# Node tiles store their Gelu outputs by row, and the experts' slots gather them by a list of tokens

### Which function is being tuned?

```python
def _L0_ffn_ref(x, W1, b1, Wg, bg, Wd, bd):      # x: (1, 3125, 256), HID = 1024, E = 8
    xf = x.reshape(-1, orig_shape[-1])
    H = jax.nn.gelu(xf @ W1 + b1, approximate=False)
    probs = jax.nn.softmax((H @ Wg + bg) / TEMP, axis=-1)
    assign = jnp.argmax(probs, axis=-1)
    out = jnp.zeros_like(xf)
    for e in range(Wd.shape[0]):
        y = H @ Wd[e] + bd[e]
        sel = (assign == e)[:, None]
        out = out + jnp.where(sel, probs[:, e:e + 1] * y, 0.0)
    return out.reshape(orig_shape)

x = x + _L0_gnn_ref(_layernorm(x, axis=-1), ...)
x = x + _L0_ffn_ref(_layernorm(x, axis=-1)[None], ...)[0]
```

### What does the change do?

Each node tile's Gelu outputs are transposed back to one node a partition (`turn_back`), copied from the bank (`hidden_rows`) and stored with the node's residual row as one row of 1280 values in `node_rows` (`store_rows`). The next tile's lift waits for that copy. After the rank part, two one-hots on VectorE and 25 accumulated matmuls turn the nodes' positions into a list of nodes and probabilities per slot. For every slot one indirect DMA gathers 128 rows of 1280 values (`read_rows`), TensorE transposes them in eight pieces, and the experts' matmuls follow. The scatter of records, the clearing of `sorted_tokens`, the second lift with its Gelu and VectorE's pass that kept the normed row go.

```diff
-        msrt = nc.dram_tensor("sorted_tokens", [(MSLOTS + 1) * L, MREC], F32, kind="Internal").ap()
+        rows = nc.dram_tensor("node_rows", [NT * L, HID + D], F32, kind="Internal").ap()
+        mr = [recs.rearrange("p t c -> p (t c)")[:, n * (HID + D):(n + 1) * (HID + D)] for n in range(4)]
...
-                    if 0 <= t - RING - 2 < PIECES_M:
-                        clear_tokens(t - RING - 2)
...
# GpSimd
-            for t in range(NT):
-                gp.indirect_dma_start(out=msrt[:, :], out_offset=bass.IndirectOffsetOnAxis(ap=mpi[:, t:t + 1], axis=0),
-                                      in_=recs[:, t, :], in_offset=None).then_inc(s["tok_out"], 16)
+            gp.wait_ge(s["rows_out"], 16 * NT)
+            for par in range(2):
+                gp.wait_ge(st_h[par], 16 * ((NT + 1 - par) // 2))
+            gp.wait_ge(s["ids_rdy"], 1)
+            def read_rows(k):
+                if k >= 4:
+                    gp.wait_ge(s["my_sb"], k + 1)
+                gp.indirect_dma_start(out=mr[k % 4], out_offset=None, in_=rows[:, :],
+                                      in_offset=bass.IndirectOffsetOnAxis(ap=row_of[:, k:k + 1], axis=0)).then_inc(ld_mr[k % 4], 16)
+            for k in range(4):
+                read_rows(k)
+            for k in range(MSURE - 4):
+                write_rows(k)
+                read_rows(k + 4)
...
# ScalarE
+            def hidden_rows(h):
+                def run(t, par):
+                    act.wait_ge(s["hr_ps"], 2 * t + h + 1)
+                    if t >= 2 and h == 0:
+                        act.wait_ge(st_h[par], 16 * (t // 2))
+                    act.activation(hr[par][:, h * HALF * L:(h + 1) * HALF * L], ps[6 + h][:, :], ACT.Copy).then_inc(s["hr_sb"], 1)
+                return run
+            def store_rows(t, par):
+                act.wait_ge(s["y_read"], t + 1 + 1)
+                act.dma_start(rows[t * L:(t + 1) * L, HID:HID + D], res[:, t, :]).then_inc(s["rows_out"], 16)
+                act.wait_ge(s["hr_sb"], 2 * t + 2 + 2)
+                act.dma_start(rows[t * L:(t + 1) * L, 0:HID], hr[par]).then_inc(st_h[par], 16)
             def fused():
-                stages((((2, squares, 0),), ((7, gathered, 0), (4, turned_h, 0), (6, gelu(0), 0)), (),
+                stages((((7, hidden_rows(0), 0), (2, squares, 0)), ((7, gathered, 0), (7, hidden_rows(1), 0), (4, turned_h, 0), (6, gelu(0), 0)),
+                                   ((7, store_rows, 0),),
                                    ((3, silu, 0), (6, gelu(1), 0), (5, turned_x, 0))))
...
             def turned_m(t, par):
-                act.wait_ge(s["mt_ps"], t + 1)
-                act.activation(ht[par], ps[par][:, 0:D].rearrange("p (k n) -> p k n", k=2), ACT.Copy).then_inc(s["mt_sb"], 1)
-            def gelu_m(t, par):
                 act.wait_ge(s["mh_ps"], t + 1)
                 act.wait_ge(s["my_ps"], t + 1)
-                gelus(2 + 2 * par, hh2[par], 0)
-                gelus(3 + 2 * par, hh2[par], HALF).then_inc(s["mh_sb"], 1)
+                for h in range(2):
+                    done = act.activation(hh2[par][:, h * HALF:(h + 1) * HALF, :].rearrange("p j n -> p (j n)"), ps[2 + 2 * par + h][:, :], ACT.Copy)
+                done.then_inc(s["mh_sb"], 1)
...
# TensorE
             def lift(h):
                 def run(t, par):
                     pe.wait_ge(s["tx_sb"], t + 1 + 2)
-                    pe.wait_ge(s["h_sb"], 2 * t + h + 1)
+                    pe.wait_ge(s["hr_sb"], 2 * t + h + 1)
...
+            def turn_back(h):
+                def run(t, par):
+                    pe.wait_ge(s["h_sb"], 2 * t + h + 1 + 2)
+                    for m in range(HALF):
+                        done = nc.tensor.transpose(ps[6 + h][:, m * L:(m + 1) * L], hh[:, h * HALF + m, :], ident[:, :])
+                    done.then_inc(s["hr_ps"], 1)
+                return run
...
-                        ((7, gate, 0), (3, n1, 0), (6, lift(0), 0), (4, turn_h, 0)),
+                        ((7, gate, 0), (7, turn_back(1), 0), (3, n1, 0), (6, lift(0), 0), (4, turn_h, 0)),
                         ((0, sums(1), 0), (4, n2, 0), (7, logits, 0)),
-                        ((6, lift(1), 0), (5, turn_x, 0))))
+                        ((6, lift(1), 0), (6, turn_back(0), 0), (5, turn_x, 0))))
...
+            pe.wait_ge(s["vals_rdy"], 1)
+            for t in range(NT):
+                if t % STEP == 0:
+                    pe.wait_ge(s["hot_rdy"], t // STEP + 1)
+                done = nc.tensor.matmul(ps[5][:, 0:2 * MSLOTS], row_hot[:, t, :], slot_vals[:, t, :, :].rearrange("p v k -> p (v k)"),
+                                        start=(t == 0), stop=(t == NT - 1))
+            done.then_inc(s["list_ps"], 1)
             def turn_m(i, j):
                 par, t = j % 2, i * 4 + j
                 pe.wait_ge(ld_mr[j % 4], (i + j // 4) * 16 + 16)
-                pe.wait_ge(s["mt_sb"], t + 1)
-                turn(mr[j % 4], par).then_inc(s["mt_ps"], 1)
-
-            def lift_m(i, j):
-                par, t = j % 2, i * 4 + j
-                pe.wait_ge(s["mt_sb"], t + 1 + 2)
                 pe.wait_ge(s["mh_sb"], t + 1)
-                hidden(ps[2 + 2 * par], ht[par], 0)
-                hidden(ps[3 + 2 * par], ht[par], HALF).then_inc(s["mh_ps"], 1)
+                for m in range(HID // L):
+                    done = nc.tensor.transpose(ps[2 + 2 * par + m // HALF][:, m % HALF * L:(m % HALF + 1) * L],
+                                               mr[j % 4][:, m * L:(m + 1) * L], ident[:, :])
+                done.then_inc(s["mh_ps"], 1)
...
             turn_m(0, 0)
-            lift_m(0, 0)
             turn_m(0, 1)
             with pe.Fori(0, MSURE // 4 - 1) as i:
                 for j in range(4):
-                    lift_m(i, j + 1)
+                    expert(i, j)
                     turn_m(i, j + 2)
-                    expert(i, j)
...
# VectorE
-                    dve.tensor_scalar(hid[:, bass.ds(t, 1), :].rearrange("p a d -> p (a d)"), row, mv2[:, 1, 0:1], r2[:, 1:2],
-                                      ALU.subtract, ALU.mult).then_inc(s["hid_v"], 1)
-                    dve.wait_ge(s["hid_v"], t + 1)
...
+            dve.tensor_scalar(slot_i[:, :], mpi[:, :], L.bit_length() - 1, None, ALU.logical_shift_right)
+            dve.tensor_scalar(row_i[:, :], mpi[:, :], L - 1, None, ALU.bitwise_and).then_inc(v, 1)
+            dve.wait_ge(v, own())
+            for t0 in range(0, NT, STEP):
+                t1 = min(t0 + STEP, NT)
+                dve.tensor_tensor(row_hot[:, t0:t1, :], row_i[:, t0:t1].unsqueeze(2).broadcast_to([L, t1 - t0, L]),
+                                  keysf[:, 0:L].unsqueeze(1).broadcast_to([L, t1 - t0, L]), ALU.is_equal).then_inc(s["hot_rdy"], 1)
+                if t0 == 0:
...
+            dve.wait_ge(s["list_ps"], 1)
+            dve.tensor_copy(slot_prob[:, :], ps[5][:, MSLOTS:2 * MSLOTS])
+            dve.tensor_scalar(row_of[:, :], ps[5][:, 0:MSLOTS], -1.0, float(TAG), ALU.mult, ALU.add).then_inc(v, 1)
+            dve.tensor_scalar(node_of[:, :], ps[5][:, 0:MSLOTS], -1.0, float(TAG), ALU.mult, ALU.add)
```

More of the change, by code:

```diff
@@ L48 @@
 PIECES = 4
-PIECES_M = 8
 LATE = 12
@@ L54 @@
 BASE_MAX = (NT - 1) * L
-MREC = 2 * D + 2
+MREC = 2 * D
 MSLOTS = (N - NE) // L + NE
@@ L157, in gnn_moe @@
         hh = take(HID).rearrange("p (j n) -> p j n", j=HID // L)
-        mr = [take(MREC) for _ in range(4)]
+        hr = [take(HID) for _ in range(2)]
         where_at = at_node
@@ L165, in gnn_moe @@
         kcm = take(MSLOTS * NE).rearrange("p (k e) -> p k e", e=NE)
-        tix, eix, pad, mpos = (take(NT) for _ in range(4))
+        tix, eix, pad, mpos, tag, prob = (take(NT) for _ in range(6))
         cnt, slf, csl, off = (take(NE + 1) for _ in range(4))
-        kex = take(MSLOTS)
-        cni, kei, kused, mpi = (take(n).bitcast(I32) for n in (NE + 1, MSLOTS, MSLOTS, NT))
+        kex, slot_prob = take(MSLOTS), take(MSLOTS)
+        cni, kei, kused, mpi, row_i, slot_i, node_of, row_of = (take(n).bitcast(I32) for n in (NE + 1, MSLOTS, MSLOTS, NT, NT, NT, MSLOTS, MSLOTS))
+        row_hot = hid[:, :, 0:L]
+        slot_vals = hid[:, :, L:L + 2 * MSLOTS].rearrange("p t (v k) -> p t v k", v=2)
         hh2 = [hh, take(HID).rearrange("p (j n) -> p j n", j=HID // L)]
@@ L259, in gnn_moe @@
         kio = sb("kio", [L, MSLOTS])
-        oix = [sb(f"oix{n}", [L, 1], I32) for n in range(4)]
+        sl_p = [sb(f"sl_p{n}", [L, 1]) for n in range(4)]
         ps = [ctx.enter_context(nc.psum_tensor(f"bank{n}", [L, 512], F32)) for n in (0, 3, 4, 5, 6, 7)]
@@ L269, in gnn_moe @@
         sl_oh6 = [ps[7][:, W + n * TB * W:W + (n + 1) * TB * W].rearrange("p (b w) -> p b w", w=W) for n in range(2)]
-        names = """turns ld_idx ld_dsti set_v ld_w1 ld_bn2 ld_w0 ld_w ld_late dup_set zfill zfill2 zfill_m zeros_set msets consts tbl_out v
+        names = """turns ld_idx ld_dsti set_v ld_w1 ld_bn2 ld_w0 ld_w ld_late dup_set zfill zfill2 zeros_set msets consts tbl_out v
```

(91 more changed lines are left out.)

### What did one profiled run look like?

The page is one execution under the profiler, slowest core; times in us unless marked ns, Lnnn a source line. Parts: engine busy times, 40 slices in busy tenths (PEclk is TensorE's granted clock), DMA queues, the critical chain, the costliest instruction groups (busy, mean ns, idle before and its releaser), DMA issues.

```text
span 1173.6 us, 21766 instructions
## 1 busy us (share of the span) xinstructions
PE 839.8 (72%) x7430; PEld 702.8 (60%) x7431; DVE 720.7 (61%) x1852; ACT 360.6 (31%) x936; POOL 494.4 (42%) x538
## 2 busy tenths in 40 slices
PE   2655744235777787666647899999984079999996
PEld 1533433224666666555525788888873069999895
DVE  5888778666888888888756788888753001111111
ACT  2223342132232233112002344444442034444331
POOL 0477777777777775777710111110110701111111
PEclk9995766565766756566656899999998589999998
DMA  8788295556445444433335451011180511111110
GB/s 265 201 209 226 66 239 148 150 139 180 117 120 135 117 109 128 131 106 106 81 98 139 122 131 31 26 30 32 39 286 6 210 60 54 48 47 53 51 52 19
DMA packets 113403, 132.23 MB, mean 113 GB/s; under 512 B 44895, under 2 KB 84405, under 8 KB 113175
## 3 DMA queue, kind: packets, MB, share of 16 engines
q1 hardware_dynamic: 82375, 97.23, 30.9%
q0 software_dynamic: 16704, 25.54, 6.8%
q10 hardware_dynamic: 14224, 8.17, 2.8%
HBM read 68.13 MB, written 63.40 MB: 112 GB/s over the span
## 4 chain that ended last, share of the span: by engine, by line
PE 58%; DVE 20%; issue 11%; POOL 5%; DMA 3%; ACT 2%; ACTq 0%; POOLq 0%; DVEq 0%; SPq 0%
PE bank L1011 17%; PE bank L892 11%; PE bank L1110 8%; POOL sorted_edges L521 4%; DVE arena L1285 4%; PE bank L984 3%; PE bank L975 3%; PE bank L953 3%; DVE work L1296 3%; PE bank L849 2%; PE bank L1004 2%; PE bank L872 2%; DVE work L1301 2%; PE bank L787 1%; DVE work L1325 1%
## 5 line engine op out<-in xcount | busy, mean ns | idle before, releaser
L521 POOL DMA_INDIRECT sorted_edges<-work x416 | 410.3, 986 | 180.9 <-issue 167.2
L1011 PE MATMUL bank<-work,w_sb 128*128 128x128 f32 x1728 | 211.5, 279 | 4.9 <-ACT work L759 2.9
L1011 PEld LDWEIGHTS bank<-work,w_sb 128*128 128x128 f32 x1728 | 206.5, 195 | 9.2 <-issue 3.0
L728 ACT ACTIVATE arena<-bank,b1c 128x128 f32<-128x128 f32 x432 | 119.9, 377 | 151.4 <-PE bank L1011 151.3
L892 PE MATMUL bank<-recs,w_sb 80*64 80x144 f32 (+2 forms) x912 | 116.1, 434 | 66.0 <-DVE arena L1355 28.9
L892 PEld LDWEIGHTS bank<-recs,w_sb 80*64 80x64 f32 (+2 forms) x912 | 97.0, 215 | 81.6 <-issue 81.6
L1734 DVE TENSOR_TENSOR work<-bank,arena 128x256 f32<-128x256 f32 x29 | 12.3, 425 | 171.1 <-PE bank L1110 171.1
L534 POOL TENSOR_SCALAR v<-mv 128x2 f32<-128x2 f32 x27 | 10.4, 387 | 253.1 <-DVE mv L1526 210.3
L553 POOL DMA_INDIRECT out_x<-work,oix x29 | 28.5, 984 | 198.1 <-DVE work L1736 183.4
L1110 PE MATMUL bank<-arena 128*128 x464 | 104.8, 379 | 0.0
L612 ACT ACTIVATE arena<-bank,from_p 128x1024 bf16<-128x1024 f32 x52 | 57.7, 1110 | 138.3 <-PE bank L822 121.5
(11 more groups left out here) (209 smaller groups left out, 1261.6 us busy)
## 6 DMA issues: line engine op xcount, KB each, us to landing
arena<-in_edge_rows SPq DMA_DIRECT2D x26, 584.0 KB, 4.6
sorted_edges<-work SPq DMA_DIRECT2D x8, 1850.0 KB
arena<-in_L_ffn_Wd SPq DMA_DIRECT2D x8, 1024.0 KB, 12.0
arena<-sorted_tokens SPq DMA_DIRECT2D x29, 257.0 KB, 2.7
arena<-sorted_edges SPq DMA_DIRECT2D x25, 296.0 KB, 2.9
sorted_edges<-work POOLq DMA_INDIRECT x416
sorted_tokens<-work SPq DMA_DIRECT2D x6, 1028.0 KB, 7.3
w_sb<-sorted_edges SPq DMA_DIRECT2D x19, 296.0 KB, 3.0
```

Of the source, the lines that this page charges most:

```text
L521: gp.indirect_dma_start(out=srt[:, :], out_offset=bass.IndirectOffsetOnAxis(ap=posi[:, c * CHUNK + t:c * CHUNK + t + 1], axis=0), in_=rec[ ...
L728: done = act.activation(out_[:, lo + m, :], ps[bank][:, m * L:(m + 1) * L], ACT.Gelu, bias=b1c[:, lo + m:lo + m + 1])
L1011: done = nc.tensor.matmul(out_[:, m * L:(m + 1) * L], w1_sb[:, k, (lo + m) * L:(lo + m + 1) * L], a[:, k, :], start=(k == 0), stop=(k == 1))
```

### How long did it take before?

| what | value |
|---|---|
| median time of 3 runs | 1171.31 us (1171.09 to 1173.09) |
| the profiled execution: its own time | 1175.37 us |
| the profiled execution: its span | 1173.6 us |
| node stage, most of it (680 to 880 us), granted TensorE clock | 1.00 of full speed |
| DMA from 840 to 880 us, while the experts' weights load | 237 GB/s |
| ACT copy of 128x512 f32 out of a bank (L705), mean | 620 ns |
| VectorE tensor_tensor of 128x1152 f32 (L1471), mean | 1358 ns |
| POOL's scatters (L548), each, with 0.30 us between two | 963 ns |
| `sorted_tokens` loads, 257 KB each, from issue to landing | 2.7 us |
| end of the gate's last matmuls (L1045) | 895.8 us |

### Did it help?

The kernel now needs 6.3% less time.

The changed kernel takes 1097.49 us (median of 4, 1095.49 to 1102.92) against 1171.87 us before (median of 4): ratio 0.9372, 95% interval 0.9336 to 0.9408, 74 us less. The profiled execution has a span of 1093.8 us, against 1173.6 us before.

The account below looks back on a forecast made before the run. The prediction took TensorE, busy without a gap, to bound node and expert stages: 1171.3 + 25 (transposes back) - 24 (earlier first turn) - 84 (expert stage) = 1088 us, range 1073 to 1108 us.

Parts of the forecast that it names:

- A slot takes 3.4 us of expert matmuls and 1.0 us of transposes, 4.4 us.: Expert stage: eight transposes replace the second lift (3.83 us) and one turn (0.25 us), leaving 4.4 us a slot on TensorE.
- terms for the old slot: Expert stage before: second lift 3.83 us, one turn 0.25 us, expert matmuls 3.4 us; counting records gave 7.1 us a slot.
- 7.6 us of 8.8 us allowed: Expert stage: estimate for a 655 KB gather, issued only when the row four slots back is finished.
- the case named as slower: Gathers and row stores at a third of 237 GB/s: 8.3 us a slot, kernel 1195 us with node-stage stalls; slower 0.05.
- The stage needs some 135 us.: Expert stage: 29 slots at 4.4 us, 3.5 us until the first expert, 4 us for a slow clock; 84 us less.
- 3.5 and 4 us were counted: Start of the expert stage: 3.5 us until the first expert and 4 us for a slow clock.
- Eight transposes cost 1.0 us a tile, 25 us in all.: Node stage: eight 128x128 transposes added to each of 25 tiles on TensorE, 25 us more with nothing to hide them.
- The first turn some 24 us earlier: Between node and expert stages: one-hots, matmul passes, conversions and first gather replace 25 scatters, bringing the first turn 24 us earlier.
- 50 short matmul passes mostly beside the one-hots: Between the stages: the list's 50 passes on TensorE would run mostly beside VectorE's one-hots of about 7 us.

### Why was the prediction right?

**The outcome and its cause.** The forecast was 1088 us, 1073 to 1108 us; measured were 1097.5 us. The main cause is that TensorE no longer does the second lift: 32 records a slot, in a stage where it is the limit. A slot went from 7.25 to 4.32 us and the expert stage from 218.3 to 141.1 us. With only 30 of those 32 records a slot left out of the kernel before, it took 1095.1 us (ratio 0.9337) and its expert stage 140.4 us; with 32 records a slot added to the changed kernel, it took 1184.2 us (1.0097) and a slot 7.90 us. In the profiled executions the remaining parts nearly cancel: 12.8 us more until the last logits, 15.9 us less between them and the first turn.

**"A slot takes 3.4 us of expert matmuls and 1.0 us of transposes, 4.4 us."** Right: 4.32 us. (Its terms for the old slot, 3.83, 0.25 and 3.4 us, add up to 7.5 us where its count of records gave 7.1 us; measured were 7.25 us. The old slot does not enter the sum.) The forecast was built from TensorE's own rows, because TensorE was busy for the whole window, and the rival limits (two GpSimd issues a slot, gathers of 655 KB, copies on ACT) each stayed below it, the gathers only just. From the end of a slot's expert matmuls to the landing of the gather that waits for them, the forecast estimated 7.6 us of 8.8 us allowed; in a steady slot it took about 7.9 us, and the transposes began to load the rows 0.4 us later. Gathers landed 4.6 us after issue and made TensorE wait 3.3 us in all, once the first was there; the case named as slower, gathers at a third of the 237 GB/s of the weight loads, did not occur: the stage moved 165 to 180 GB/s and no more was asked of it.

**"The stage needs some 135 us."** It needed 141.1 us. The slots were right; what was missing were single stops. When TensorE leaves its loop, 4.84 us pass in which it waits for nothing that the profile shows, and the next expert's matmuls take 6.24 us in place of 3.62 us at a granted clock that had dropped (0.57 on average from 1040 to 1046 us): 7.5 us together. The kernel before stops at the same place for only 2.02 us. What the stop is, is not shown; from 1034 to 1041 us the only DMAs are gathers and scatters, so no loading of instructions is seen in it. One late gather cost 1.84 us. Against that, the start was a little shorter than forecast (5.1 us until the first expert and 1.6 us for the low clock within it, where 3.5 and 4 us were counted), and so was each slot.

**"Eight transposes cost 1.0 us a tile, 25 us in all."** The mechanism was right, the size was too high. (The tile itself took 10.04 us before, not the 10.4 us that the forecast got by counting records.) The period of a tile grew to 10.87 us, that is 0.10 us a transpose in place of the 0.125 us read from two short weight loads, and the last tiles, where TensorE waits anyway, took less. From first to last logits the stage grew by 17.3 us. With six of the eight transposes left out it took 13.7 us less and the kernel 1078.1 us; what was left of the growth, 3.6 us, is no more than the two transposes that stayed, so no cost of the copies and the row stores shows.

The other 4.5 us, by which the first logits came earlier than before, are not explained by the change's parts: with the clearing of HBM put back the first logits came at 662.6 us, with VectorE's pass put back at 668.7 us, and neither run was slower than the changed kernel. In one further run with the same node stage they came at 679.0 us. After the first logits, four executions with the same node stage took 423.8 to 427.1 us to their end, so nearly all of their spread lies before them. That stretch runs at a clock that rises at different moments from run to run; that this is the whole reason is argued, not shown.

**"The first turn some 24 us earlier" after the node stage.** It came 15.9 us earlier. The step that failed is "50 short matmul passes mostly beside the one-hots". The passes began only when the values were there, at 924.06 us, and took 10.93 us at a granted clock of 0.50 (1.2 GHz), while the last one-hot was ready at about 926.5 us: 8.5 us of the list stood alone on the path. The trace has the weight loads busy for 10.74 of 10.93 us, 0.215 us for each of 50, though only 64 columns are moved. The Trainium skill, "TensorE: Matmul & The Clock Gate", section on LDWEIGHTS, makes a load's time the number of columns of the stationary operand over 1.2 GHz; for 128 columns that is an estimate of 107 ns. The trace agrees at the full clock, where each transpose, with one such load, takes 0.10 us in the node stage, and sixteen loads of 32 columns take 0.41 us, four of 128 columns 0.47 us; at half the clock the list's loads take twice that. With idle matmuls put in ahead of the list the clock rose to 1.00, but after 3.0 us of waiting the list ran at 0.50 again and took 10.93 us, so what it would cost at the full clock is not shown.

That the sum came so close is partly luck, because errors of both signs met: +12.8 instead of +25 us in the node stage, of which 4.5 us are the earlier start that no part of the change explains, 8 us too much taken off between the stages, 7 us too much in the expert stage. In the profiled executions that left 79.8 us less where 83 us were forecast; the medians differ by only 74 us, because the profiled execution of the kernel before was 4 us slower than its median and that of the changed kernel 2 us faster.

### What carries over to other kernels?

Where one engine is busy for the whole of a stage, count what a change takes from it and adds to it by its own rows, and check every other engine, and the time from issuing a transfer to its landing, against the new, shorter period; this gave the slot within 0.1 us. Recomputing against storing is then a plain comparison: 32 records a slot less, against 8 transposes a tile and 6 more a slot, with the traffic hidden, here with 0.4 us to spare. A short run of matmuls after an idle stretch should be priced as it ran here, at half clock and by its weight loads, and not be put beside the work it waits for unless its first operand comes early.

### What did the runs show of the hardware?

- With the idle matmuls ahead of the list, TensorE idled for 3.9 us and then had records from 924.0 us on; the granted clock was 0.50 until 928 us, 0.86 from 928 to 930 us and 1.00 from 930 us. After 3.0 us without records, from 932.56 us, it was 0.50 again. In the list it stayed at 0.50 for all of 10.93 us, with records throughout, in all six executions traced.
- An indirect gather of 128 rows of 5120 bytes takes GpSimd 0.97 us, no more than a scatter of 128 rows of 2056 bytes (0.96 us), and lands after 4.6 us, against 2.5 us for a scatter of 128 output rows of 1024 bytes. The Trainium skill, "DMA: Bandwidth & Descriptors", section "Anatomy of one DMA — SWDGE (gpsimd) path", fits 2.0 us plus the bytes over 436 GB/s, an estimate of 3.5 us for these 655 KB; the measured 4.6 us decides.
- The start of the node stage differs between executions: the first logits came between 662.6 and 679.0 us in the six profiled executions with this change, whose node stages differ by little, and the times of the changed kernel spread over 7 us (1095.49 to 1102.92).
